# Difference of the views and residual sum by TensorE, fusion in two VectorE operations, small chains run between large ones

## The edit

TensorE's products for a chunk now leave in PSUM, per block of 128 nodes, three fields of 128 columns: the difference of the two views' products (the weights `RS` get a negated copy of their second part in front, and the bias `b1 - b2` is taken once), the gate's argument, and the second view's product plus the residual, which is added by a product of the identity with `XR`. The fusion is then two VectorE operations that read PSUM; the copy `SUMS`, the subtraction and the addition of `XR` are gone. The hyperbolic chain is written with fewer operations. The small chains on VectorE become generators: each piece is issued after a large operation (`advance`), and the wait for a piece is placed ahead of the next piece of its chain, rather than right behind it. The places in the tables are changed accordingly.

```diff
 
 
 
-DVE_FIRST = {"m2m": -2.17, "affine": -0.77, "q": 1.24, "stats2": 2.38, "curv0": 3.59, "curv1": 6.59,
-    "nm2": 10.49, "fuse": 11, "stats1": 11.01, "curv2": 11.36, "nm1": 12.62, "tc": 20.89, "k": 24.2, "beta": 26.3}
+DVE_FIRST = {"m2m": -2.17, "affine": 0.25, "q": 1.24, "curv": 3.59, "nm2": 10.49, "fuse": 11, "n8": 11.01,
+    "nm1": 12.62, "tc": 20.89, "k": 24.2, "beta": 26.3}
 ACT_FIRST = {"mx": -2.51, "tq": 3.85, "tanh": 11.79, "x1": 12.28, "x1t": 16.33, "y1": 19.15, "ln": 24.2, "scale": 26.2}
 PE_FIRST = {"l0": 0.04, "tr": 10.34, "mx": 11.53}
 POOL_FIRST = {"m2m": -3.83, "stats2": 1.96, "resid": 7.25, "stats1": 7.69, "curv2": 11.7}
...
@@ -312,10 +312,13 @@
             def __init__(self, eng, s, nop=False):
                 self.eng, self.s, self.nop, self.n = eng, s, nop, 0
 
-            def __call__(self, ins):
+            def mark(self, ins):
                 self.n += 1
                 ins.then_inc(self.s, 1)
-                self.eng.wait_ge(self.s, self.n)
+                return self.n
+
+            def __call__(self, ins):
+                self.eng.wait_ge(self.s, self.mark(ins))
                 if self.nop:
...
                 if event == "tanh" and front is not None:
                     act.wait_ge(S["l0_mm"], front + 1)
...
-            a.activation(RS[:, :], PS[:, 6, 0:2 * P], ACT.Copy).then_inc(S["rm_ready"], 1)
+            a.activation(RS[:, 0:P], PS[:, 6, P:2 * P], ACT.Copy, scale=-1.0)
+            a.activation(RS[:, P:3 * P], PS[:, 6, 0:2 * P], ACT.Copy).then_inc(S["rm_ready"], 1)
...
 
+            def pause(ins):
+
+                mark = link.mark(ins)
+                yield
+                dve.wait_ge(S["dve_link"], mark)
+
+            aside = []
+
+            def advance():
+
+                for part in list(aside):
+                    if next(part, aside) is aside:
+                        aside.remove(part)
+
+            def finish():
+                while aside:
+                    advance()
+
+            def main(part):
+
+                for _ in part:
+                    advance()
+
             def stats(src, mv, var, done):
                 blocks = mv.shape[1]
                 for t in range(blocks):
                     last = v.bn_stats(BS[:, t, :], src[:, blk(t)])
-                link(last)
+                yield from pause(last)
                 dve.nop(nofuse=True)
                 for t in range(blocks):
                     last = v.bn_aggr(mv[:, t, :], BS[:, t, :])
-                link(last)
+                yield from pause(last)
                 v.tensor_scalar(var, mv[:, :, 1], LN_EPS, None, ALU.add).then_inc(S[done], 1)
 
...
                                 ALU.subtract).then_inc(S["lo"], 1)
+                advance()
 
             def prepare(k):
...
                 if k in (8, 9):
...
+            def curvature(back):
+
+                dve.wait_ge(S["tq"], back + 1)
+                if back == 0:
+                    dve.wait_ge(S["y2_ready"], 1)
+                    v.tensor_scalar(y21[:, :], y2[:, :], 1.0, None, ALU.add)
+                v.scalar_tensor_tensor(out=r["rsc"], in0=r["th"], scalar=MAX_NORM, in1=r["minv"], op0=ALU.min, op1=ALU.mult)
+                yield from pause(v.tensor_scalar(r["tq"], r["th"], MAX_NORM, None, ALU.min))
+                v.tensor_tensor(r["x2"], r["tq"], r["tq"], ALU.mult)
+                yield from pause(v.scalar_tensor_tensor(out=r["w"], in0=r["rsc"], scalar=2.0, in1=PXY[:, back % 2, :], op0=ALU.mult, op1=ALU.mult))
+                v.scalar_tensor_tensor(out=r["den"], in0=r["x2"], scalar=y2[:, 0:1], in1=r["w"], op0=ALU.mult, op1=ALU.add)
+                v.tensor_tensor(r["sum"], r["x2"], r["w"], ALU.add)
+                v.tensor_scalar(r["b"], r["x2"], -1.0, 1.0, ALU.mult, ALU.add)
+                yield from pause(v.scalar_tensor_tensor(out=r["ra"], in0=r["w"], scalar=y21[:, 0:1], in1=r["rsc"], op0=ALU.add, op1=ALU.mult))
+                yield from pause(v.tensor_scalar(r["den"], r["den"], 1.0, MIN_NORM, ALU.add, ALU.max))
+                yield from pause(v.reciprocal(r["den"], r["den"]))
+                v.scalar_tensor_tensor(out=pair["n"][:, BLK:], in0=r["sum"], scalar=y2[:, 0:1], in1=r["den"], op0=ALU.add, op1=ALU.mult)
+                v.tensor_tensor(r["ra"], r["ra"], r["den"], ALU.mult)
+                yield from pause(v.tensor_tensor(r["b"], r["b"], r["den"], ALU.mult))
+
+            def square_norm():
+
+                yield from pause(v.scalar_tensor_tensor(out=r["sq"], in0=r["rs2"], scalar=float(P), in1=r["rs2"], op0=ALU.mult, op1=ALU.mult))
+                yield from pause(v.tensor_tensor(pair["n"][:, 0:BLK], r["sq"], MV2[:, :, 1], ALU.mult))
+
+            def series(p8):
+
+                v.tensor_scalar(p8["ser"], p8["n"], 0.2, 1.0 / 3.0, ALU.mult, ALU.add)
+                v.tensor_scalar(p8["near"], p8["n"], SERIES_BELOW2, None, ALU.is_lt)
+                yield from pause(v.tensor_scalar(p8["far"], p8["n"], SERIES_BELOW2, 0.5, ALU.is_ge, ALU.mult))
+                v.tensor_tensor(p8["far"], p8["far"], p8["inv"], ALU.mult)
+                yield from pause(v.tensor_tensor(p8["ser"], p8["ser"], p8["n"], ALU.mult))
+                yield from pause(v.scalar_tensor_tensor(out=p8["near"], in0=p8["ser"], scalar=1.0, in1=p8["near"], op0=ALU.add, op1=ALU.mult))
+
+            def factor(c, p8, back):
+
+                dve.wait_ge(S["lns"], CURVED[c])
+                yield from pause(v.tensor_tensor(p8["la"], p8["la"], p8["lb"], ALU.subtract))
+                yield from pause(v.tensor_tensor(p8["la"], p8["la"], p8["far"], ALU.mult))
+                yield from pause(v.tensor_tensor(p8["k"], p8["la"], p8["near"], ALU.add))
+                if back is not None:
+                    v.tensor_tensor(r["alpha"], r["ra"], pair["k"][:, BLK:], ALU.mult)
+                    v.tensor_tensor(r["beta"], r["b"], pair["k"][:, BLK:], ALU.mult).then_inc(S["alphabeta"], 1)
+
+            def fuse(front):
+                fu = FUB[front % 2]
+                dve.wait_ge(S["tanh"], front + 1)
+                wait_n(dve, "x1_ready", front - 1)
+
+                yield from pause(v.scalar_tensor_tensor(out=v4(fu[:, :]), in0=v4(TH[:, :]), scalar=1.0, in1=E[:, :, 0:P],
+                                                        op0=ALU.add, op1=ALU.mult))
+                v.scalar_tensor_tensor(out=v4(fu[:, :]), in0=v4(fu[:, :]), scalar=0.5, in1=E[:, :, 2 * P:3 * P],
+                                       op0=ALU.mult, op1=ALU.add).then_inc(S["fused"], 1)
+                yield
+                dve.wait_ge(S["fused"], front + 1)
+                yield from stats(fu, MV1, r["v1"], "v1")
+
+            def affine(late):
+                fu = FUB[late % 2]
+                dve.wait_ge(S["y1"], late + 1)
+                yield from pause(v.tensor_tensor(v4(fu[:, :]), v4(fu[:, :]), b4(GOUT[:, :]), ALU.mult))
+                dve.wait_ge(S["resid"], late + 1)
+                yield from pause(v.tensor_tensor(fu[:, :], fu[:, :], XRB[:, late % 2, :], ALU.add))
+                wait_n(dve, "x1_ready", late)
+                yield from stats(fu, MV2, r["v2"], "v2")
 
             def first(event, c):
                 front, late, back = rows_at(c)
                 part = slice(0 if late is not None else BLK, 2 * BLK if back is not None else BLK)
                 p8 = {k: t[:, part] for k, t in pair.items()}
+                some = late is not None or back is not None
                 if event == "m2m" and back is not None:
                     dve.wait_ge(S["sq1"], back + 1)
                     v.tensor_scalar(r["m2m"], M2[:, back % 2, :], MIN_NORM2, None, ALU.max).then_inc(S["m2m"], 1)
+                    advance()
+                if event == "k" and some:
+                    finish()
+                    aside.append(factor(c, p8, back))
+                if event == "affine" and late is not None:
+                    main(affine(late))
                 if event == "q" and back is not None:
+                    finish()
+                    dve.wait_ge(S["m2m"], back + 1)
+                    v.tensor_tensor(r["mk"], r["m2m"], pair["k"][:, 0:BLK], ALU.mult).then_inc(S["mk"], 1)
+                    dve.wait_ge(S["mk"], back + 1)
                     dve.wait_ge(S["minv"], back + 1)
-                    link(v.tensor_tensor(r["t"], r["m2m"], r["minv"], ALU.mult))
-                    v.tensor_tensor(r["q"], r["t"], pair["k"][:, 0:BLK], ALU.mult).then_inc(S["q"], 1)
...
+                    v.tensor_tensor(r["q"], r["mk"], r["minv"], ALU.mult).then_inc(S["q"], 1)
                 if event == "beta" and back is not None:
+                    finish()
...
+                if event == "curv" and back is not None:
+                    aside.append(curvature(back))
+                    advance()
+                if event == "nm2" and late is not None:
+                    dve.wait_ge(S["rs2"], late + 1)
+                    neg_mean(MV2, r["rs2"], r["nm2"], "nm2")
+                    aside.append(square_norm())
```

(87 more changed lines are left out.)

## The program it belongs to

```python
x_norm = layernorm(x, g_in, b_in)
gate   = one_hot(argmax(softmax(x_norm @ Wn + bn + gumbel(u))))[:, 1]
view1  = x_norm
view2  = (adj * gate[:, None] * gate[None, :]) @ x_norm
g      = sigmoid(concat([view1, view2]) @ Wg + bg)
fused  = g * (view1 @ W1 + b1) + (1 - g) * (view2 @ W2 + b2)
x      = layernorm(x + layernorm(fused + x, g_out, b_out))

res = mobius_matvec(weight, x);  h = proj(mobius_add(proj(res), hyp_bias))
h   = proj(expmap0(adj @ logmap0(h)));  h = proj(expmap0(relu(logmap0(h))))
out = layernorm(x + h)
```

## Where the time went without the edit

| | us |
|---|---|
| median of 3 runs (lowest, highest) | 539.64 (538.19, 540.29) |
| the profiled execution's own time | 536.16 |
| its span, first to last instruction, slowest core (core 2) | 534.3 |
| spans of the 8 cores | 525.1 to 534.3 |
| TensorE busy (share of the span) | 445.8 (83%) |
| VectorE busy | 365.0 (68%) |
| ScalarE busy | 287.7 (54%) |
| GpSimd busy | 271.1 (51%) |
| mean granted TensorE clock, core 2 | 0.914 of full speed |

### Its profile

One profiled execution on the slowest core, in us unless ns is written; L12 is line 12 of the kernel. 1 busy time (PEld: TensorE's weight loads), 2 busy tenths in 40 slices (PEclk: granted clock), 3 DMA queues, 4 the chain that ended last, 5 costly groups with the idle time before them and its releaser, 6 DMA issues.

```text
span 534.3 us, 6340 instructions; the slowest of 8 cores (525.1 to 534.3 us)
## 1 busy us (share of the span) xinstructions
PE 445.8 (83%) x1695; PEld 288.5 (54%) x1695; DVE 365.0 (68%) x1399; ACT 287.7 (54%) x613; POOL 271.1 (51%) x256
## 2 busy tenths in 40 slices
PE   7778999988889598979999988989998789772960
PEld 3555644456558456646666665557665457451630
DVE  3699980046569547697878787589676678587545
ACT  5778630045467242757386738365655556457632
POOL 4313006678537716844763847467845886123202
PEclk9555999999999979987999999989999999988795
DMA  7699899999999996898895879977985865473000
GB/s 201 197 306 340 243 303 273 289 310 330 340 334 274 302 310 209 219 266 233 238 302 206 250 241 275 294 235 240 309 285 126 290 169 201 118 276 118 2 1 29
DMA packets 40060, 126.68 MB, mean 237 GB/s; under 512 B 5201, under 2 KB 13442, under 8 KB 35154
## 3 DMA queue, kind: packets, MB, share of 16 engines
q0 software_dynamic: 17344, 73.74, 43.0%
q1 hardware_dynamic: 20450, 48.62, 31.9%
q10 hardware_dynamic: 2224, 3.83, 1.9%
HBM read 118.94 MB, written 7.23 MB: 236 GB/s over the span
## 4 chain that ended last, share of the span: by engine, by line
PE 31%; DVE 28%; DMA 13%; POOL 11%; issue 7%; ACT 7%; ACTq 1%; SPq 0%; DVEq 0%; POOLq 0%
DMA A<-in_wide_dram,NODE 7%; PE PS L1349 6%; PE PS L1356 5%; POOL A L617 5%; DMA A<-in_panels_dram,NODE 5%; PE PS L1319 5%; DVE AL L1007 4%; DVE BS L918 3%; PE PS L1277 2%; POOL XGF L622 2%; PE PS L1279 2%; PE PS L1281 2%; ACT AH L791 2%; PE PS L1406 2%; PE PS L1407 2%
## 5 line engine op out<-in xcount | busy, mean ns | idle before, releaser
L1007 DVE TENSOR_TENSOR AL<-A,AH 128x1024 fp32r<-128x1024 f32 x94 | 112.3, 1222 | 44.6 <-ACT AH L791 41.9
L791 ACT ACTIVATE AH<-A 128x1024 fp32r<-128x1024 f32 x94 | 95.1, 1047 | 47.9 <-DMA A<-in_wide_dram,NODE 37.0
L617 POOL DMA_INDIRECT A<-in_panels_dram,NODE x72 | 83.9, 1166 | 45.2 <-PE PS L1349 21.5
L1277 PE MATMUL PS<-AH,XGH 128*128 128x512 f32 x188 | 71.5, 456 | 29.4 <-DVE AL L1007 26.1
L1349 PE MATMUL PS<-A,XGF 128*128 128x512 f32 x152 | 70.3, 597 | 0.6 <-issue 0.6
L1319 PE MATMUL PS<-A,XT 128*128 128x384 f32 x192 | 65.9, 493 | 1.5 <-DVE XT L1165 1.5
L1277 PEld LDWEIGHTS PS<-AH,XGH 128*128 128x128 f32 x188 | 35.1, 198 | 53.8 <-DVE AL L1007 40.9
L1281 PE MATMUL PS<-AH,XGL 128*128 128x512 f32 x188 | 62.4, 408 | 0.0
L1279 PE MATMUL PS<-AL,XGH 128*128 128x512 f32 x188 | 62.4, 408 | 0.0
L677 POOL TENSOR_TENSOR r_rs<-r_v,NHALF 128x4 f32<-128x4 f32 x24 | 28.9, 1204 | 57.5 <-DVE r_v L924 57.5
L1319 PEld LDWEIGHTS PS<-A,XT 128*128 128x128 f32 x192 | 36.4, 194 | 25.3 <-issue 4.4
(11 more groups left out here) (241 smaller groups left out, 807.7 us busy)
## 6 DMA issues: line engine op xcount, KB each, us to landing
A<-in_near_dram SPq DMA_DIRECT2D x24, 768.0 KB
A<-in_dense_dram SPq DMA_DIRECT2D x12, 1024.0 KB
xg_scratch<-PICK SPq DMA_DIRECT2D x12, 256.0 KB
GB<-gate_scratch SPq DMA_DIRECT2D x12, 256.0 KB
XNT<-xnt_scratch SPq DMA_DIRECT2D x12, 256.0 KB
XR<-in_x_dram SPq DMA_DIRECT2D x12, 256.0 KB
XALL<-in_x_dram SPq DMA_DIRECT2D x2, 1024.0 KB, 10.4
A<-in_panels_dram,NODE POOLq DMA_INDIRECT x72
```

Of the source, the lines that this page charges most:

```text
L617: return pool.indirect_dma_start(out=out, out_offset=None, in_=source, in_offset=rows, element_offset=offset)
L791: a.activation(high(m), loaded(m), ACT.Copy).then_inc(S["hi"], 1)
L1007: v.tensor_tensor(low(m), loaded(m), high(m).bitcast(F32), ALU.subtract).then_inc(S["lo"], 1)
L1277: p.matmul(acc, hi, high(m)[:, cols], start=start, stop=False)
```

## Expected

The prediction took TensorE to set the loop's pace, at about 97% busy. From 539.6 us it added 4 for the loop and took off 2.5 at the end: 541 us, 8 in 10 between 530 and 550.

## Measured

Run time went up by 0.58%.

| | before | after |
|---|---|---|
| median of 20 runs (lowest, highest), us | 538.92 (538.11, 542.03) | 541.34 (539.75, 544.74) |
| ratio after to before, 95% interval | | 1.0058 [1.0043, 1.0074] |
| the profiled execution's own time, us | 536.16 | 543.41 |
| its span, slowest core, us | 534.3 (core 2) | 541.7 (core 7) |
| TensorE, VectorE, ScalarE busy on that core, us | 445.8, 365.0, 287.7 | 461.3, 329.2, 282.0 |

The kernel is slower by 0.58%, about 3.1 of 539 us. The windows view of the kernel after, core 7, answers to the earlier trace rows; its columns are the same.

What follows compares the result with a forecast made beforehand.

Steps and rivals of the forecast that it cites:

- three near chances: Whole kernel: faster by over 0.5% 0.34, within 0.5% 0.28, slower 0.38.
- 4.5 us given back and 3 added: Last 84 us: longer products at half clock add about 3 us; fusion, copy and shorter chains return about 2 + 2.5.
- The end would be 1.5 to 2.5 us shorter: Last 84 us, where TensorE waits on chains: 1.5 to 2.5 us off in all.
- The added products cost TensorE 0.43 us a block: TensorE: 128 more f32 columns twice a block, 0.43 us, 20.6 us over 48 blocks at the high clock.
- The loop would be 4 us longer: Loop of chunks: some waits for VectorE stay beside TensorE's added work, so 4 us more.
- the 17 us that the loop was to bring TensorE: Loop, 200 to 450 us: about ten chunks raise TensorE's busy time from 225 to 242 us.
- The interleaving takes little away: VectorE's small chains: only about 0.03 us idle ahead of a linked operation; mainly the next large operation starts sooner.
- seven fewer operations of 0.17 us a chunk: VectorE: about seven small operations of 0.17 us removed per chunk, part of near 2.6 us a chunk saved.
- The other side, 531 us: Loop: VectorE's chains hold it, a third of its 31 us returns, added columns fill idle TensorE; no separate chance given.

Runs made afterwards that it cites:

- chains alone: Changed kernel with m2m back behind the affine, and products, copy and fusion of the kernel before; 534.64 us beside 538.68 before, ratio 0.9893.
- both: Changed kernel, its fusion and chains kept, with only m2m put back behind factor and affine in VectorE's last loops; 535.38 us beside 534.55 before, ratio 1.0012.
- fusion alone: Kernel before with the change's products, weights, bias and two-operation fusion; chains, links and places as before; 533.68 us beside 534.55 before, ratio 0.9976.

## Review

### Why the prediction was right in its sum and wrong in both of its terms

The forecast was 541 us, range 530 to 550, with slower as the likeliest of three near chances; 541.34 us and 0.58% slower were measured. Its sum was a loop longer by 4 us and an end shorter by 1.5 to 2.5 us. It took 2.5 there, though its own parts, 4.5 us given back and 3 added, make 1.5. The loop (first product of the second chunk to that of the last chunk) came out 0.7 us longer, and the end stretch behind it 3.3 us longer. That the sum held is luck: the two misses cancel.

**The main cause: one place in the table for VectorE's last loops.** The change put `m2m`, a 128x4 operation that waits for ScalarE's squares, ahead of the affine and of the factor, for which everything was there. VectorE takes its work in order, so it idled 3.13 and 3.58 us in front of `m2m`. With `m2m` back behind the affine and the factor, the changed kernel took 1.0012 [0.9986, 1.0037] of the kernel before, where it had taken 1.0058 [1.0043, 1.0074]; `m2m` moved ahead of both in the kernel before, with nothing else changed, made that one 1.0076 [1.0048, 1.0103]. The path from the last chunk's first product to the last product for the second layer, means over the cores in us ("order put back" is the changed kernel with `m2m` back behind both, "order alone, in before" the kernel before with `m2m` ahead of both):

| step | before | after | order put back | order alone, in before |
|---|---|---|---|---|
| first product to gate tanh | 6.8 | 7.9 | 7.5 | 6.5 |
| to end of first normalization | 9.3 | 8.4 | 8.3 | 9.5 |
| to affine | 1.6 | 4.4 | 1.1 | 3.7 |
| to second normalization | 6.9 | 6.1 | 6.1 | 6.9 |
| to end of the squares | 7.6 | 7.6 | 7.6 | 7.6 |
| to scaling (of the chunk before) with alpha | -0.1 | 1.8 | 1.1 | 1.6 |
| to the last rows for the second product | 9.6 | 8.6 | 8.6 | 9.6 |
| to the last product's end | 6.7 | 6.9 | 6.7 | 7.1 |
| sum | 48.4 | 51.7 | 46.9 | 52.6 |

The rows "to affine" and "to scaling" hold 2.8 + 1.9 = 4.7 us of new waiting; without them the end would have been 1.4 us shorter. Of the 1.9 us, 1.1 stay with `m2m` back in its place: there the factor's pieces are put aside until a large operation is issued, none comes before `m2m`, and VectorE idles 2.94 us with the factor's input ready. The Trainium skill, page "TensorE: Matmul & The Clock Gate", section "Architectural detail: the array is 16× 32×32, not 1× 128×128", says that the queue of VectorE is a strict FIFO; the trace agrees, with the last affine's input ready at 481.18 us on core 2 and its start at 485.58, behind `m2m`.

Point by point:

- *The end would be 1.5 to 2.5 us shorter.* This step failed. The prediction added what operations were saved and didn't read the new order in the diff's table against the wait of each event; the end came out 3.3 us longer. Its parts were nearer: the longer products cost 1.1 us ahead of the gate tanh in place of 3 (it had priced all of the added columns at the lower clock), fusion and chains gave 2.8 in place of 4.5, and with `m2m` put back the end is 1.5 us shorter.
- *The added products cost TensorE 0.43 us a block, 20.6 us in all.* Right: 1.03 us a block became 1.46, and without them TensorE's busy time is 19.6 us less.
- *The loop would be 4 us longer.* Mis-sized: 0.7 us were measured, and the term that missed is the 17 us that the loop was to bring TensorE. Its busy time there rose by 11.3 us, since before the change the loop ran 12.3 us at the lower of TensorE's two clock levels (1.2 of 2.4 GHz) and after it 2.6 us (table below). A block's first 256 columns take 0.85 us there and 0.43 above, so half of the 9.7 us, 4.9, is an estimate of what that gave back; with it the work grew by 16. That TensorE sets the pace was right for the changed kernel: leaving the products out shortens its loop by 10.9 us.
- *The interleaving takes little away, since a linked small operation has only 0.03 us of idle time ahead of it.* This step failed too. The chains took 22.4 us from VectorE's busy time (365.0 to 342.6 with the chains alone), where seven fewer operations of 0.17 us a chunk make 14, and that kernel took 0.9893 [0.9825, 0.9962] of before. How much of that gain in time is the interleaving, and how much the shorter chains and the new places in the loop, the runs don't part. The idle time of a group doesn't show a link's cost: linked small operations start 0.20 us apart, independent ones 0.07 us.
- *The other side, 531 us, if VectorE's chains hold the loop.* They hold part of it only while the products are not added; the added columns did not just fill idle time.

The loop in parts, means over the cores in us, of one execution each (with `m2m` back in its place in "chains alone" and in "both"):

| loop | before | fusion alone | chains alone | both | after | after, added products left out |
|---|---|---|---|---|---|---|
| length | 261.8 | 260.7 | 256.0 | 262.3 | 262.5 | 251.6 |
| TensorE busy | 237.1 | 247.1 | 234.5 | 248.4 | 248.4 | 233.5 |
| TensorE idle | 24.7 | 13.6 | 21.5 | 13.9 | 14.0 | 18.1 |
| at TensorE's lower clock | 12.3 | 0.3 | 6.0 | 2.7 | 2.6 | 6.4 |
| VectorE busy | 200.1 | 186.6 | 182.0 | 170.2 | 169.1 | 170.0 |

With the added products in, the loop is as long whether VectorE is busy 186.6 us in it (fusion alone) or 170.2 (the chains on top): TensorE, busy 247 to 248 us, sets the pace, and further relief of VectorE earns nothing. Without them the chains shorten it by 5.8 us, 2.6 of TensorE's busy time, as less of it runs at the lower clock, and 3.2 of its idle time. So the fusion costs nothing beside the old chains, where its columns fill 11.1 us of idle time and the clock stays up, and 6.3 us beside the new ones, which had taken part of both. The clock is not a matter of one execution: the mean granted clock over all runs was 0.923 with the fusion alone and 0.922 with both, beside 0.914 for the kernel before.

What the runs don't settle: why TensorE falls to its lower level less often with the products in. And a loop's length of one execution says little to within 2 us: kernels with the same loop differ by up to 1.8 us in it, and with the chains alone the two cores that never fell to the lower level took 251.8 and 252.7 us, the one that spent 10.3 us there 262.5.

### What to carry to other kernels

Where engines take a fixed order, read a diff's table as a program: for every event that moves, ask what it waits for and what stands ready behind it; here one event, moved by less than a step, made most of the loss. Two changes that relieve the same engine need not add up when one of them pays on another engine: here the chains alone gained 1.1%, the fusion alone 0.24%, and both together, even in the good order, nothing, since TensorE then set the pace. And try such a change in parts, since a gain and a loss of one size look like no effect.

### What the runs showed of the hardware

A small VectorE operation between two large ones was almost free here. In the kernel before, the two 128x512 operations of the affine start 0.73 us apart (485.69 and 486.42); in the kernel after also 0.73 us (485.58 and 486.31), with a 128x8 operation started in between at 486.19. Independent 128x8 operations start 0.07 us apart (484.76, 484.83), linked ones 0.20 us (487.14, 487.34), though each is shown as 0.16 or 0.17 us long. The Trainium skill, page "VectorE: DVE Perf Modes", section "The DRAIN you can't avoid", says that a semaphore behind each of eight copies cost nothing extra over one behind the last. Between operations as small as these, where the engine also waits for that semaphore, the measurement here is 0.13 us each.

The added columns of the last chunk cost less than the 3 us reckoned, because only part of that chunk's products ran at the lower clock. On core 0, in both kernels, TensorE idles 2.63 us ahead of the chunk's first product and then runs at its lower level (1.2 of 2.4 GHz). In the windows view, first before and then after, PEclk is the granted clock:

```profile
core 0: us, PE busy (x) PEld busy (x) DVE busy (x) ACT busy (x) POOL busy (x), PEclk, DMA share, GB/s
462.70:468.10 5.40, 5.40 (x14) 4.14 (x15) 4.79 (x24) 3.77 (x14) 1.43 (x2) 0.50 1.02 335
468.10:470.10 2.00, 1.50 (x7) 0.90 (x6) 1.39 (x11) 0.47 (x1) 0.59 (x1) 1.00 0.98 304
```

```profile
468.10:473.50 5.40, 5.40 (x14) 3.74 (x15) 3.41 (x13) 3.72 (x13) 1.01 (x1) 0.50 0.98 350
473.50:476.70 3.20, 3.20 (x15) 2.01 (x13) 2.11 (x17) 0.21 (x1) 1.01 (x1) 1.00 0.80 332
```

5.4 us in both, so what the change adds runs at the higher level: four blocks of 0.43 us, 1.7 us. ScalarE's copy, which took the 0.50 us ahead of the gate tanh, is gone. That leaves 1.2 us, and the path from the first product to the gate tanh grew from 7.5 to 8.7 us on this core. On the mean of the cores it grew by 1.1 us, with 3.5 us of it at the lower level before and 3.4 after, from 0 to 5.9 us on single cores. Why the cores differ in that, the runs don't show.
